# Text-query attention probabilities turned by products with a diagonal of reciprocal row sums

## The diff under test

GpSimd no longer scales the exponentials. It writes the reciprocal sums of a half's two groups onto two 128x128 diagonals (the identity times the sums, in one operation per half), and TensorE multiplies the unscaled exponentials with a diagonal where it turned the scaled ones by the identity. The 32 text keys are turned by four products, one for each group, straight from `probs`, where one transpose turned a packed tile of them. So `probs` is read until the text keys are turned, and ScalarE's exponentials of image `b` wait for that of image `b-2`. The diagonals lie in space that the image stage has left, so GpSimd's first text operation waits for the last keys.

```diff
-        probs_tx = scratch[:, o:o + 2 * RG * NT].rearrange("p (s r c) -> p s r c", s=2, r=RG)
...
+        diag = [[v.rearrange("p (r q) -> p r q", r=2) for v in pair] for pair in (
+            (work[:, O_NT:O_NT + 2 * P], work[:, O_NT + 2 * P:O_NT + 4 * P]),
+            (work[:, O_NT + 4 * P:O_NT + 6 * P], n1[:, 1, :]))]
...
             def text_scale(b):
                 s = b % 2
+                if b == 0:
+                    pool.wait_ge(s_k, B + 1)
                 for half in range(2):
                     pool.wait_ge(s_trs, 2 * b + half + 1)
+                    if b >= 2:
+                        pool.wait_ge(s_tT, 2 * (b - 2) + half + 1)
+                        pool.wait_ge(s_tTx, b - 1)
                     groups = slice(2 * half, 2 * half + 2)
-                    for keys, dst in ((slice(0, NI), probs[:, s, groups, 0:NI]), (slice(NI, T), probs_tx[:, s, groups, :])):
-                        src = probs[:, s, groups, keys]
-                        if keys.start and b >= 2:
-                            pool.wait_ge(s_tTx, b - 1)
-                        last = nc.gpsimd.tensor_tensor(dst, src, rsum[:, s, groups, None].broadcast_to(list(src.shape)),
-                                                       ALU.mult)
-                    last.then_inc(s_tP, 1)
+                    nc.gpsimd.tensor_tensor(diag[s][half], ident[:, None, :].broadcast_to([P, 2, P]),
+                                            rsum[:, s, groups, None].broadcast_to([P, 2, P]), ALU.mult
+                                            ).then_inc(s_tP, 1)
...
                 if b >= 2:
                     act.wait_ge(s_tT, 2 * (b - 2) + half + 1)
+                    act.wait_ge(s_tTx, b - 1)
...
-                        last = nc.tensor.transpose(turned_ps[half][:, kt * NI + i * P:kt * NI + i * P + P],
-                                                   src[:, kt * P:kt * P + P], ident[:])
+                        last = nc.tensor.matmul(turned_ps[half][:, kt * NI + i * P:kt * NI + i * P + P],
+                                                src[:, kt * P:kt * P + P], diag[b % 2][half][:, i, :],
+                                                start=True, stop=True)
...
-                nc.tensor.transpose(turned_tx[:, at:at + P], probs_tx[:, b % 2].rearrange("p r k -> p (r k)"), ident[:]
-                                    ).then_inc(s_tTx, 1)
+                for r in range(RG):
+                    last = nc.tensor.matmul(turned_tx[32 * r:32 * r + 32, at:at + P], probs[:, b % 2, r, NI:T],
+                                            diag[b % 2][r // 2][:, r % 2, :], start=True, stop=True)
+                last.then_inc(s_tTx, 1)
```

More of the change, by code:

```diff
@@ L204, in early_fusion_kernel @@
         wr_sb = carve(P, DC, E)
+        O_NT = used[0]
         n_t = carve(P, DC, NI)
```

## The program it belongs to

```python
scores = jnp.einsum('bqhd,bkhd->bhqk', q, k) * scale
causal = jnp.tril(jnp.ones((t, t), dtype=bool))
scores = jnp.where(causal, scores, -jnp.inf)
probs = jax.nn.softmax(scores, axis=-1)
ctx = jnp.einsum('bhqk,bkhd->bqhd', probs, v).reshape(b, t, d)
...
h = h + attn(_layernorm(h))     # then h + experts(_layernorm(h))
```

## Where the time went without the edit

| | |
|---|---|
| median of 3 executions | 652.33 us (651.96 to 656.67) |
| profiled execution, its own time | 655.78 us |
| its span in the trace | 653.8 us |
| TensorE busy | 592.0 us, 91% |
| VectorE / ScalarE / GpSimd busy | 353.9 / 298.4 / 267.1 us |
| mean granted TensorE clock | 0.967 |
| text stage, from the first to the last turned half | about 257 to 295 us of the span |

### Its profile

One profiled execution on the slowest core, in us unless ns is written; L12 is line 12 of the kernel. 1 busy time (PEld: TensorE's weight loads), 2 busy tenths in 40 slices (PEclk: granted clock), 3 DMA queues, 4 the chain that ended last, 5 costly groups with the idle time before them and its releaser, 6 DMA issues.

```text
span 653.8 us, 17908 instructions
## 1 busy us (share of the span) xinstructions
PE 592.0 (91%) x6944; PEld 493.2 (75%) x6945; DVE 353.9 (54%) x762; ACT 298.4 (46%) x728; POOL 267.1 (41%) x320
## 2 busy tenths in 40 slices
PE   8788999999999999978999999999999999999700
PEld 6556676766767667547999999999999999999600
DVE  4466877878888888774684122233223322332155
ACT  2747657585743525453566633433333333333123
POOL 7101112020112102664374457767554555455347
PEclk9889999999999999899999999999999999999955
DMA  7774757667421283746422222222222122222154
GB/s 238 246 268 130 254 161 273 201 218 257 143 68 50 73 350 138 285 148 211 100 41 38 37 33 38 34 40 32 39 34 40 32 40 38 34 32 41 17 162 135
DMA packets 38028, 77.64 MB, mean 119 GB/s; under 512 B 6512, under 2 KB 26160, under 8 KB 35792
## 3 DMA queue, kind: packets, MB, share of 16 engines
q1 hardware_dynamic: 28240, 65.23, 29.1%
q0 software_dynamic: 9728, 11.56, 11.0%
HBM read 62.98 MB, written 13.79 MB: 117 GB/s over the span
## 4 chain that ended last, share of the span: by engine, by line
PE 69%; ACT 8%; DVE 8%; DMA 4%; issue 3%; POOL 3%; DVEq 2%; SPq 1%; POOLq 1%; ACTq 0%
PE quad L851 24%; PE bank L891 22%; DMA region<-table 4%; ACT region L1193 3%; DVE work L1367 3%; PE bank L1745 2%; PE bank L1867 2%; PE bank L1845 2%; ACT region L1161 2%; PE quad L1818 2%; PE quad L1785 1%; PE bank L840 1%; POOL scratch L1140 1%; PE quad L1755 1%; ACT scratch L1183 1%
## 5 line engine op out<-in xcount | busy, mean ns | idle before, releaser
L851 PEld LDWEIGHTS quad<-work,scratch 128*128 128x128 f32 x1376 | 160.1, 192 | 2.8 <-ACT work L505 0.7
L851 PE MATMUL quad<-work,scratch 128*128 128x128 f32 x1376 | 160.9, 275 | 0.5 <-ACT work L505 0.5
L891 PE MATMUL bank<-region,work 128*128 x688 | 155.5, 379 | 0.0
L891 PEld LDWEIGHTS bank<-region,work 128*128 128x128 f32 x688 | 127.4, 190 | 15.6
L447 POOL DMA_INDIRECT sum_rows<-work x43 | 82.9, 1928 | 116.7 <-DVE work L757 113.8
L754 DVE TENSOR_TENSOR work<-bank,work 128x256 f32<-128x256 f32 x43 | 18.2, 424 | 165.0 <-PE bank L891 163.8
L505 ACT ACTIVATE work<-bank 128x256 f32<-128x256 f32 x42 | 16.1, 384 | 175.2 <-PE bank L840 175.2
L513 ACT ACTIVATE work<-quad,scratch 128x128 f32<-128x128 f32 x344 | 93.4, 392 | 4.6 <-PE quad L851 4.6
L1367 DVE TENSOR_REDUCE work<-quad 128x4 f32<-128x1024 f32 (+1 forms) x48 | 56.5, 1220 | 16.9 <-PE quad L1781 13.5
L1193 ACT ACTIVATE region<-quad 128x1024 f32<-128x1024 f32 x48 | 46.7, 1029 | 32.4 <-PE quad L1818 31.0
L1161 ACT ACTIVATE region<-region 128x1000 f32<-128x1000 f32 x52 | 53.7, 1040 | 14.7 <-DMA region<-table 14.5
(11 more groups left out here) (288 smaller groups left out, 868.1 us busy)
## 6 DMA issues: line engine op xcount, KB each, us to landing
region<-table SPq DMA_DIRECT2D x64, 500.0 KB, 4.4
region<-w SPq DMA_DIRECT2D x16, 1024.0 KB, 8.7
region<-sum_rows SPq DMA_DIRECT2D x9, 256.0 KB, 4.5
work<-x_patches SPq DMA_DIRECT2D x8, 256.0 KB, 5.2
n_rows<-region SPq DMA_DIRECT2D x8, 256.0 KB, 4.3
sum_rows<-region SPq DMA_DIRECT2D x8, 256.0 KB, 4.5
out<-region SPq DMA_DIRECT2D x8, 256.0 KB, 2.2
early_rows<-region SPq DMA_DIRECT2D x4, 256.0 KB, 6.5
```

The source lines that it names most:

```text
L851: last = nc.tensor.matmul(hid[par][c // 4][:, c % 4 * P:c % 4 * P + P], w1_cur[:, par, k, c * P:c * P + P], xg_t[:, k, :], start=(k == 0), ...
L891: last = nc.tensor.matmul(y_ps[par][:, 0:D], h_t[:, par, c, :], w2_sb[:, e, c, :], start=(c == 0), stop=(c == FC - 1))
```

## Expected

In the text stage, some 38 of 652 us, a loop over TensorE, VectorE, ScalarE and GpSimd was taken to set the pace, no engine being full. A gain of 4 less 1, about 3 us, gave 649.3 us, range 645.5 to 653.0.

## On the chip

The kernel now needs 1.1% more time.

The changed kernel is slower: 660.37 us median (657.26 to 663.37, six runs) against 653.11 us (650.75 to 656.67), ratio 1.0107 with a 95% interval of 1.0076 to 1.0138. The forecast was 649.3 us in a range of 645.5 to 653.0.

A forecast was written before the change was run, and what follows sets the result against it.

The forecast's parts named there:

- The step that failed: Turning in the text stage: products have the operand forms of the transposes, so their pace should stay; no cost was added.
- The text keys: TensorE's turning of each image's text keys: four products replace one transpose, at about 30 ns each, so little.
- GpSimd's step: GpSimd in the text stage: one 256-element operation of some 650 ns per half replaces a pair of 1.30 to 1.36 us.
- The gain of 4 us: Text stage: most of TensorE's 4.0 us of waits for GpSimd, and about 1.3 us at its end, partly overlapping.
- The new wait: ScalarE's exponentials at image 2: bites once, the first half some 2 us later; 1 us taken off the gain.
- The strongest way to the other side: GpSimd's two-broadcast operation costs as much as the pair, image 2's exponentials cost 2 us: about 654.5 us; slower by over 1%: 0.04.

## Review

### Why the prediction was wrong

**The main cause.** In the change TensorE turns the probabilities with f32 products where it used transposes, and an f32 product of the same operand form runs as two pieces where a transpose is one. A piece is one matmul record of TensorE in the trace. The turning in the text stage went from 64 pieces and 10.9 us to 128 pieces and 18.4 us, 7.5 us more. The ratio to the kernel before is 1.0107 (1.0076 to 1.0138) for the change. With the transposes put back into the changed kernel (the probabilities then stay unscaled) it fell to 1.0027 (0.9987 to 1.0066); with products by the plain identity put into the kernel before, and nothing else, it rose to 1.0040 (1.0013 to 1.0067). Span times mean granted clock, a rough measure of the time at TensorE's full clock, was 635.4 to 642.6 us in all 26 runs of kernels with the products, and 624.4 to 635.0 us in the runs of kernels without of which the clock is on record.

**The step that failed.** The prediction said that products have the operand forms of the transposes, so that their pace should stay; the sum had nothing for them. The forms are the same and so is the pace of one piece; the number of pieces is not. A transpose of 128x128 f32 is one weight load and one matmul in the trace (four of them took 0.60 us in a row), and a product is two of each (a half's four products took 1.09 us). The profile before held the answer, in the up-projection of the experts, an f32 product of the same form (128x128 by 128x128):

```profile
L851 PE MATMUL quad<-work,scratch 128*128 128x128 f32 x1376 | 160.9, 275 | 0.5 <-ACT work L505 0.5
```

It shows 1376 pieces, and the 43 blocks of rows in the expert layers need 43 x 8 x 2 = 688 products. The Trainium skill, "Perfetto Trace Analysis", section Transposes, says that a logical transpose should be a transpose and not a standard matmul, since the transpose skips arithmetic. The runs here agree that the transpose is the cheaper one, at 64 pieces against 128; what is skipped they do not show. The Trainium skill, "TensorE: Matmul & The Clock Gate", section Terms, calls the transpose mode four times faster for f32; here it was two times in pieces (64 against 128) and 1.09 to 0.60 us in time, and the measurement decides.

**The text keys.** Four products with 32-column weights in place of one transpose were priced at about 30 ns each, from a line of 64 that took 2.0 us. Those 64 were pieces, of 32 products, so the same doubling was overlooked there and the price is about 60 ns. The change shows it: 8 pieces in 0.35 us for an image's four products. In all the text keys took 3.2 us where they took 2.2 us, a small miss.

**GpSimd's step.** Put at 650 ns from the two forms before; it took 677 ns. That most of TensorE's waits for GpSimd would go was right as well: 4.0 us before, 0.7 us with the shorter step and transposes. The gain of 4 us that was added up from this was too large, for two reasons. The first is that about half of the waiting moved: TensorE's waits in the stage were 5.5 us in all before and 3.9 us with the shorter step and transposes, with the new wait of the exponentials at image 2 and without it. In the kernel without that wait TensorE stood 2.0 us for ScalarE's copies of the turned blocks, where it had stood 1.1 us. The second is that added work on TensorE hides the same waits: with products alone and the long scaling still in, it waited 0.5 us for GpSimd. With the shorter step alone (transposes, and no new wait at image 2) the time was 653.95 us, ratio 1.0020 (0.9980 to 1.0060): no gain shows on the median. The stage in its one trace was 2.83 us shorter, of which 1.7 us is a fall of the clock in the trace before, so the step was worth about 1.1 us there. The traces of all kernels began the stage at 249.93 to 254.74 us, so what comes ahead of the change moves by more than that.

**The new wait.** The wait of ScalarE's exponentials for the turned text keys was said to bite once, at image 2, for 1 us. It bites once, and TensorE stood 1.06 us. Freed of it, the changed kernel took 657.76 us, ratio 1.0063 (1.0022 to 1.0104), and its stage went from 47.11 to 45.51 us. So the wait may add some 1.6 us by the stage and 2.6 by the medians; the two intervals overlap, and its share in the change is not settled beyond that. What was not foreseen is that a wait can come with a lower clock: the kernel before with this wait alone took 662.16 us, and a trace of a run of 661.79 us shows TensorE at half clock from the stall on for some 27 us, more than half of the stage. In another trace of that kernel (655.92 us) the same stall was not followed at once by a fall, so why the clock falls stays open. In the trace of the change the clock stayed at 2.4 GHz through the stage, and its six runs had mean clocks of 0.966 to 0.973, so this is not what made the change slow.

**The strongest way to the other side** named an operation on GpSimd for the diagonal as dear as the old pair, and a stall of the whole 2 us at image 2. The first did not come, the second in small; the loss came from a term that the sum had at zero.

In the traces, one of each kernel, the stage adds up: 42.97 us before, 40.14 with the shorter step alone, 45.51 with the products as well, 47.11 with the stall too (the stage of before holds a fall of the clock to 0.72 from 268 to 274 us, 1.7 us of its length; the other three hold none). The products are the largest of these steps, 5.37 us. With that fall taken off it is 5.8 us from before to the change; the medians differ by 7.26 us, and where the rest lies was not found.

### What to carry to other kernels

Multiplying by a diagonal while turning looks free, since a transpose is itself a product with the identity, but in f32 it is not: count the pieces of a product and of a transpose in the profile before pricing a swap of one for the other. Work taken from an engine that TensorE waits for is worth at most that wait, and less where the next engine in the loop is waited for instead: here 4.0 us of waits for GpSimd became 0.7, and all waits only fell from 5.5 to 3.9 us. Moved onto TensorE the work must cost less than that, and here it was 7.5 us of turning. A new wait should be looked at for the clock of the runs that have it as well as for its own length, and a stage of one trace should be compared at like clock.

### What the runs showed of the hardware

- An f32 128x128 product is two pieces with a weight load of 191 ns each, a transpose one piece with a load of 145 ns (means in the stage); the matmul pieces last 275 and 273 ns (medians).
- A stop of TensorE of 1.1 us was followed by the half clock for some 27 us in one trace of the kernel before with the new wait. In another trace of the same kernel the clock fell some 3 us after the stop, for about 3.3 us, and a second time from about 284 to 294 us. The kernel before stood 1.1 us until 285.60 us, and the clock stayed at 1.00. In the three traced kernels with products the clock stayed at 1.00 from 250 to 298 us, in the changed one with the same stop in it; in four of the five traces with transposes and the old or the new step it fell within that stretch, in the fifth only behind it, at about 300 us. Over all runs the mean clock was 0.965 to 0.976 in the 26 with products and 0.942 to 0.976 in those with transposes of which it is on record. What decides this was not tried.
- GpSimd's operation with both inputs broadcast, 256 elements out, took 677 ns on average in the change (634 to 677 ns over the four traces that have it), in line with 1087 ns for 512 and 328 ns for 64 elements with one broadcast input.
